# Second attention of a decoder layer: reciprocal and scaling of P moved from GpSimd to VectorE

**Profile.** One profiled execution on the slowest core, in us unless ns is written; L12 is line 12 of the kernel. 1 busy time (PEld: TensorE's weight loads), 2 busy tenths in 40 slices (PEclk: granted clock), 3 DMA queues, 4 the chain that ended last, 5 costly groups with the idle time before them and its releaser, 6 DMA issues.

```text
span 911.3 us, 12096 instructions
## 1 busy us (share of the span) xinstructions
PE 730.6 (80%) x4431; PEld 469.0 (51%) x4431; DVE 444.4 (49%) x1020; ACT 319.6 (35%) x672; POOL 270.3 (30%) x280
## 2 busy tenths in 40 slices
PE   3768788986778999887899986888797569999940
PEld 1524233344534556744555665677686436666620
DVE  4587665547675345777544434445523422222114
ACT  1265444523313662312566311555530012222210
POOL 5130000017322334207632214656522131111034
PEclk8789999997888999988899996999997769999985
DMA  9500003200000000000000006000034221111023
GB/s 306 183 14 3 9 3 141 79 16 24 6 3 1 3 2 1 13 1 26 1 4 2 1 0 208 24 0 1 1 139 163 80 59 47 47 42 40 24 63 98
DMA packets 33081, 42.70 MB, mean 47 GB/s; under 512 B 3872, under 2 KB 26016, under 8 KB 32768
## 3 DMA queue, kind: packets, MB, share of 16 engines
q1 hardware_dynamic: 30240, 34.36, 11.1%
q0 software_dynamic: 2640, 7.21, 2.6%
q10 hardware_dynamic: 144, 0.36, 0.1%
HBM read 26.98 MB, written 14.55 MB: 46 GB/s over the span
## 4 chain that ended last, share of the span: by engine, by line
PE 57%; DVE 20%; ACT 9%; POOL 6%; issue 5%; DMA 2%; DVEq 0%; POOLq 0%; SPq 0%; ACTq 0%
PE psS L1038 9%; DVE negmX L1140 5%; PE psK L958 5%; PE psK L1056 4%; PE psK L904 3%; PE psA L811 3%; PE psS L760 2%; ACT P3Y L1613 2%; PE psS L705 2%; PE psK L941 2%; PE psS L757 2%; POOL yg L1771 2%; PE psS L958 2%; PE psS L730 2%; PE psS L799 1%
## 5 line engine op out<-in xcount | busy, mean ns | idle before, releaser
L1038 PE MATMUL psS<-ew,xeT 128*128 x184 | 85.8, 610 | 0.6 <-issue 0.6
L1140 DVE TENSOR_REDUCE negmX<-psS 128x4 f32<-128x1024 f32 (+1 forms) x62 | 73.7, 1218 | 8.3 <-PE psS L760 7.7
L1538 ACT ACTIVATE PTX<-psS 128x1024 f32<-128x1024 f32 x66 | 65.8, 1042 | 25.2 <-PE psS L786 24.4
L1729 POOL TENSOR_TENSOR rbY<-rbY,rope3s 128x512 f32<-128x512 f32 x30 | 38.2, 1272 | 98.0 <-ACT rbY L1601 98.0
L1461 DVE TENSOR_TENSOR hid<-sil,psS 128x512 f32<-128x512 f32 x23 | 15.8, 687 | 102.7 <-PE psS L1038 97.8
L1737 POOL TENSOR_TENSOR rc3Y<-sm3Y,neg 128x4 f32<-128x4 f32 x24 | 24.3, 1012 | 121.5 <-ACT P3Y L1613 121.5
L1613 ACT ACTIVATE P3Y<-psK,mx3Y 128x128 f32<-128x128 f32 x84 | 34.2, 419 | 61.0 <-DVE mx3Y L1310 61.0
L1038 PEld LDWEIGHTS psS<-ew,xeT 128*128 128x128 f32 x184 | 35.9, 196 | 36.6 <-issue 35.6
L904 PE MATMUL psK<-nTY,wq 128*128 128x256 f32 x160 | 46.0, 439 | 2.4 <-ACT P3Y L1613 2.4
L1717 POOL TENSOR_TENSOR rstd<-var,neghalf 128x2 f32<-128x2 f32 x8 | 5.6, 704 | 141.4 <-DVE var L1208 141.2
L1763 POOL DMA_INDIRECT xg<-xs_dram,gidx x23 | 21.8, 947 | 83.7 <-PE psA L1025 80.3
(11 more groups left out here) (441 smaller groups left out, 1651.7 us busy)
## 6 DMA issues: line engine op xcount, KB each, us to landing
ew<-in_e SPq DMA_DIRECT2D x24, 512.0 KB, 7.3
xs_dram<-zrow SPq DMA_DIRECT2D x1, 8192.0 KB, 26.5
y_dram<-ysb SPq DMA_DIRECT2D x23, 128.0 KB, 1.7
wq<-in_w3q SPq DMA_DIRECT2D x1, 2048.0 KB, 10.0
wo<-in_w3o SPq DMA_DIRECT2D x1, 2048.0 KB, 8.2
out<-acc SPq DMA_DIRECT2D x8, 128.0 KB, 1.8
xTsX<-in_xT SPq DMA_DIRECT2D x3, 256.0 KB, 2.7
xsX<-in_x SPq DMA_DIRECT2D x3, 256.0 KB, 2.9
```

What stands on the lines that cost most here:

```text
L1038: last = mm(psS[:, i % 2, lo // 2:lo // 2 + F], xeT[:, i % 2, k * P:(k + 1) * P], w[:, lo + k * F:lo + (k + 1) * F], start=(k == 0), stop= ...
L1140: empty(v.tensor_reduce(fr(b).negm[:, half, t, :, s, j:j + pairs], two(banks.of(name)).rearrange("p (a j k) -> p a j k", a=2, j=pairs), AX ...
L1538: empty(a_.activation(F.PT[:, (3 * g + c) % PTN, :], two(banks.of(name)), ACT.Exp, scale=HD1 ** -0.5), name)
L1729: p_.tensor_tensor(S.rb[:, i], S.rb[:, i], rope3s[:, 1, :].unsqueeze(1).broadcast_to([P, 2, T]), ALU.mult)\
```

**Timings so far.**

| what | value |
|---|---|
| median of three runs | 912.88 us |
| profiled execution, its own time | 913.04 us |
| span of the profile | 911.3 us |
| busy TensorE / VectorE / ScalarE / GpSimd | 730.6 / 444.4 / 319.6 / 270.3 us |
| chain that ended last, by engine | TensorE 57%, VectorE 20%, ScalarE 9%, GpSimd 6% |
| 280 to 345 us (first `attention13`): TensorE / VectorE / GpSimd busy, of 65 us | 60.92 / 26.76 / 18.36 us |
| 570 to 620 us (`last_two`): the same, of 50 us | 43.88 / 26.53 / 29.87 us |
| 620 to 665 us (`last_two`): the same, of 45 us | 38.23 / 22.95 / 26.31 us |
| GpSimd per round and sequence: reciprocal, first and second product (medians, Y) | 1007, 612, 1039 ns |

**Computes.**

```python
q, k = apply_rope((x @ wq) as 16 heads of 128), apply_rope((x @ wk) as 4 heads of 128)
scores = einsum('bqhd,bkhd->bhqk', q, repeat(k, 4)) / sqrt(128)
scores = where(causal, scores, finfo.min)
probs = softmax(scores, axis=-1)          # exp(s - max) * (1 / sum)
out = einsum('bhqk,bkhd->bqhd', probs, repeat(v, 4)) @ wo
```

**Modification.** The three operations leave GpSimd's part of step `e3`. A new step `n3` does them on VectorE, with `reciprocal` in place of the power of -1. Its place in ORDER differs from that of `e3`: in `attention13` it comes one round later, just ahead of the next `s3`; in `rounds3` it comes in the same round, between `p3` and `pv3`.

```diff
@@ attention13
-        values3 = k_(k, ("pv3", g - 2)) if g > 1 else []
+        values3 = (k_(k, ("pv3", g - 2)) if g > 1 else []) + (k_(k, ("n3", g - 1)) if g else [])
@@ rounds3
-             (k_(b, ("p3", c + 4)) if c + 4 < NP3 else []) + (k_(b, ("pv3", c - 1)) if 0 < c <= NC3 else [])) for c in range(NC3 + 1)]
+             (k_(b, ("p3", c + 4)) if c + 4 < NP3 else []) + (k_(b, ("n3", c)) if c < NC3 else []) + (k_(b, ("pv3", c - 1)) if 0 < c <= NC3 else [])) for c in range(NC3 + 1)]
@@ VectorE
+            def normalise3(b, c):
+                S, i = bk(b), c % 2
+                for a in range(2):
+                    banks.wait_emptied(dve, (b, "s3", 2 * c + a))
+                link(v.reciprocal(S.rc3[:, i, :], S.sm3[:, i, :]))
+                v.tensor_tensor(S.P3[:, i, :, 0:P], S.P3[:, i, :, 0:P], S.rc3[:, i, 0:2].unsqueeze(2).broadcast_to([P, 2, P]), ALU.mult)
+                v.tensor_tensor(S.P3[:, i, :, P:384], S.P3[:, i, :, P:384], S.rc3[:, i, 2:4].unsqueeze(2).broadcast_to([P, 2, T]),
+                                ALU.mult).then_inc(norm3[b], 1)
...
+                elif step == "n3":
+                    normalise3(b, n)
@@ GpSimd
-                elif step == "e3":
-                    for a in range(2):
-                        banks.wait_emptied(pool, (b, "s3", 2 * n + a))
-                    p_.tensor_tensor(S.rc3[:, i, :], S.sm3[:, i, :], neg1[:], ALU.pow).then_inc(rec3, 1)
-                    recs[0] += 1
-                    pool.wait_ge(rec3, recs[0])
-                    p_.tensor_tensor(S.P3[:, i, :, 0:P], ..., ALU.mult)
-                    p_.tensor_tensor(S.P3[:, i, :, P:384], ..., ALU.mult).then_inc(norm3[b], 1)
```

More of the change, by code:

```diff
@@ L561, in decoder_kernel @@
         max3 = [sem(f"max3_{b}") for b in range(B)]
-        rec3 = sem("rec3")
         norm3 = [sem(f"norm3_{b}") for b in range(B)]
@@ L1717, in front @@
                     p_.tensor_tensor(rstd[:], var[:], neghalf[:], ALU.pow).then_inc(rstd_ready, 1)
-            recs = [0]
             def back(b, step, n):
@@ L1733, in back @@
                     p_.tensor_tensor(S.QK3[:, 2 * n:2 * n + 2, :], S.ra[:, i], S.rb[:, i], ALU.add).then_inc(summed3[b], 1)
-                elif step == "e3":
-                    for a in range(2):
-                        banks.wait_emptied(pool, (b, "s3", 2 * n + a))
-                    p_.tensor_tensor(S.rc3[:, i, :], S.sm3[:, i, :], neg1[:], ALU.pow).then_inc(rec3, 1)
-                    recs[0] += 1
-                    pool.wait_ge(rec3, recs[0])
-                    p_.tensor_tensor(S.P3[:, i, :, 0:P], S.P3[:, i, :, 0:P], S.rc3[:, i, 0:2].unsqueeze(2).broadcast_to([P, 2, P]), ALU.mult)
-                    p_.tensor_tensor(S.P3[:, i, :, P:384], S.P3[:, i, :, P:384], S.rc3[:, i, 2:4].unsqueeze(2).broadcast_to([P, 2, T]),
-                                     ALU.mult).then_inc(norm3[b], 1)
                 elif step == "scatter":
```

**Forecast.** The prediction took TensorE as the limit in `attention13` and a loop through ScalarE and VectorE in `last_two`. Its terms 4 + 7 + 2 = 13 us, taken as +11 after absorption, gave 924 us, range 914 to 934.

**Outcome.** New time over old: 1.0333, so slower.

The changed kernel takes 944.69 us, the median of five runs (940.03 to 945.41), against 912.71 us for five runs of the kernel before. The ratio is 1.0333, with a 95% interval of 1.0306 to 1.036: slower by 3.3%, or 32.0 us between the two medians. The profiled execution is the quickest of the five, 940.03 us; its span is 938.3 us, 27.0 more than the 911.3 of before. The other four had a lower mean granted clock (0.889 to 0.893 against its 0.895).

What follows compares the result with a forecast made beforehand.

Steps and rivals of the forecast that it cites:

- GpSimd's scaling was nowhere on the way to the end: All rounds: GpSimd's 2.66 us per round of reciprocal and products is off the critical path, so removal gains little directly.
- a scaling takes 1.25 us of VectorE: VectorE's new step: reciprocal 0.25 us, products 0.61 and about 0.35, with the link 1.25 us, 32 times, 40 us.
- the rounds beside the first attention cost nearly nothing: In `attention13` TensorE is the limit, and the new step fits the 1.31 us VectorE idles ahead of the maxima.
- TensorE waits after the last such round, +4: End of `attention13`: transposes wait for V's copy-out and the scaling, about 2 us in two places, +4 us.
- a full round of sequences 2 and 3 costs +1.7 net, four +7: In `last_two`: +2.5 us, perhaps 0.7 beside GpSimd, 1.3 given back; about +1.7 in each of four rounds, +7.
- the rounds without a rotation of Y, and the first and last rounds, add some +2: In `last_two`: without Y's rotation only X's scaling counts; these and the first and last rounds add some +2 us.
- a part of such delays is absorbed where TensorE is behind: Whole kernel: delays summing to 13 us are partly absorbed where TensorE is behind, so +11 us was taken.

**Why the prediction was wrong.**

The forecast was 924 us (914 to 934), slower; the kernel took 944.69 us, slower by 32 where 11 were forecast. The direction and the place were right, the size was not.

**The main cause.** The scaling of P was put on VectorE behind raY, the first product of the rotation of the same sequence (Y stands for sequence 2 here, X for sequence 3). There it stands on the loop that sets each round in which the two sequences run beside each other. With the identical instructions of these two sequences moved ahead of that product, into VectorE's 5.27 us of idle time, the kernel took 914.93 us instead of 944.69. So VectorE's added 38.5 us of work did not cost the time; its place did.

**That GpSimd's scaling was nowhere on the way to the end: right for the rounds in which two stages overlap, wrong for one.** In the first round of sequence 2, which runs alone, the chain of the kernel before has its reciprocal and both products, 571.08 to 573.78 us. Taking them away did not help, as the new step stands there behind raY and then meets GpSimd's rotation: from the end of the exponentials to the start of the transposes it is 4.5 us after, 2.9 before.

**That a scaling takes 1.25 us of VectorE: right.** It took 1.15 to 1.24 us alone, and 38.5 us in all against 40. Two prices in it were off and made up for each other: 0.61 us for a product of 512 columns was its piece on the chain, the instruction takes 0.68, and the reciprocal of 4 columns takes 0.17, where 0.25 was that of 16.

**That the rounds beside the first attention cost nearly nothing: right.** The distance between the traces stays at -0.2 us through the rounds of one such stage and at +1.8 through the other; the step took 1.22 us of the 1.31 idle.

**That TensorE waits after the last such round, +4: right in kind, perhaps small in size.** The wait in the trace is 1.93 us, as forecast about 2; before it was 0.46. Matmuls behind it ran at 1.2 GHz in this execution (sixteen took 6.59 us instead of 4.90), but not behind the same wait in two other kernels (4.90). The profile has 3.9 us up to the first round of sequence 2. With only this part of the change in the kernel it took 918.37 us, 6.7 more than before (0.4 to 1.1%); its trace has 2.3 us up to that round.

**That a full round of sequences 2 and 3 costs +1.7 net, four +7: nearly right.** They cost +1.1, +2.5, +2.4 and +2.4, together 8.4 us. The estimate for GpSimd at work beside the new step was 0.7 us; the trace shows 1.3, as the products of Y took 0.69 and 1.75 us where those of X took 0.43 and 0.68. A product of VectorE with both inputs in SBUF that started 0.07 us behind a GpSimd sum of 1.26 us took 1.75 us and ended 0.56 us after it. The Trainium skill, page "SBUF — State Buffer", section "Who interferes with whom", has a VectorE instruction with two SBUF inputs contend with a GpSimd instruction that reads SBUF, and its section "Summary: rules for kernel authors" has the second of the two blocked until the first finishes. The trace agrees nearly: the rest of that sum, 1.19 us, and the 0.68 of the product alone would be 1.87 us, and it took 1.75. With GpSimd's rotation of sequence 2 cut to a sixteenth (the rest left out) the long product was 0.68 us and the kernel 931.35 us.

**That the rounds without a rotation of Y, and the first and last rounds, add some +2: this is the step that failed.** They cost 16.1 us: 9.2 us up to the third round, and 6.9 us in the two late ones. Slow matmuls are 9.7 of it, the longer way through VectorE the other 6.4, already three times the forecast. I had looked at the full rounds, which repeat, and gave the irregular ones a guess. In the first two the scaling of Y stands between raY and everything that TensorE needs next, and nothing there is given back by X: in the second of them 2.5 us of the shift lie between raY and the end of the copy-out. The late ones pay for X's scaling, 1.2 us each, as forecast, and for slow matmuls; with only sequence 3's scaling put back on GpSimd their cost fell from 6.9 to 1.7 us and the time to 931.77 us.

**That a part of such delays is absorbed where TensorE is behind: the reverse.** I took 2 us off the sum for it. TensorE absorbed none of them in this stage, it paid twice: matmuls ran at 1.2 GHz behind waits, in four places 9.7 us more than before (eight matmuls with V took 5.57 instead of 3.44 us, the sixteen for K of sequence 3 took 6.28 instead of 3.70, twice eight projections 3.28 instead of 1.74). No term of the prediction had the clock. With small products filling five of the waits, and the places of the scaling untouched, the kernel took 938.42 us instead of 944.69 (ratio to the kernel before 1.0198 to 1.0307, against 1.0306 to 1.036).

Between the profiles, 27.0 us apart, 3.9 us arise up to the first round of sequence 2 and 23.1 from there to the experts (9.2 + 8.4 + 6.9, less 1.4 regained later). Of those 23.1, 9.7 are slow matmuls; the other 13.4 are VectorE's longer way through the rounds, less the 1.4. The profiled execution was 4.7 us quicker than the median; the other executions had 0.002 to 0.006 less of mean granted clock, which is the likely cause of that difference, though no trace of them shows where.

**What stays open.** The split of the 13.4 us between the stretched products and the plain added work is summed from rows, not timed by itself. The clock falls in other places from run to run: with the scaling of sequences 2 and 3 back on GpSimd, this stage exactly as before the change, the kernel still fell 1.8 us behind between its second and third round and 1.7 in the first late round, both with slow matmuls. So it is not settled how much of the 9.7 us the new step brought about, and single terms below 2 us from one trace are uncertain. That the waits matter is shown by the run that filled them: it lost 1.8 us between the second and third round where the changed kernel lost 6.7.

**What to carry to other kernels.**

When work moves to an engine that is idle half the time, the idle share does not say whether it is free; look for the gap in the order of that engine's queue, and put the work into it. Here the same three instructions cost 32 us as the change placed them, 3 us once those of sequences 2 and 3 stood ahead of the rotation, and nothing, or a gain of 0.3%, once the last one of each stage was moved forward as well. Cost the first and the last rounds of a pipelined stage from their own rows, and reckon with a wait of the matmul engine that costs more than its length.

**What the runs showed of the hardware.**

- A VectorE product from SBUF that started 0.06 to 0.07 us behind a GpSimd product or sum of 1.27 us took 1.47 us (256 columns, 0.42 alone) or 1.75 us (512 columns, 0.68 alone). GpSimd's operation kept its 1.26 to 1.27 us. VectorE's product with one input in PSUM stayed at 0.69 us beside GpSimd.
- The reciprocal of 4 columns took 0.17 us on VectorE; the power of -1 took 1.01 us on GpSimd.
- TensorE's clock fell after waits of 1.3 to 1.9 us that came close together. In the kernel before, behind waits of 1.87 and 1.31 us (566 to 570 us), scores ran at half speed (two products of 256 columns 1.06 us instead of 0.60) and the transposes at 573.83 us at full speed again. In the changed kernel, behind 1.71 and 1.31 us, the scores slowed the same way, a wait of 2.42 us followed, and most of the matmuls with V behind it still took 1.06 us each instead of 0.59. Between 568 and 579 us TensorE was busy for 5.97 of 11 us. With small products in the waits of 1.71 and 2.42 us, scores and matmuls with V all ran at full speed. The stretches by time, of the kernel after (us, then busy us of each engine, granted clock, DMA):

```profile
568.00:579.00 11.00, 5.97 (x30) 4.21 (x29) 7.04 (x14) 2.88 (x10) 5.33 (x5) 0.81 0.00 0
579.00:592.00 13.00, 10.15 (x30) 6.35 (x30) 4.45 (x9) 4.79 (x14) 2.33 (x2) 0.76 0.00 0
```

- A single wait did not always bring it: behind 1.93 us the same sixteen matmuls took 6.59 us in one execution and 4.90 in those of two other kernels, and behind 2.93 us the eight projections took 3.28 us in the changed kernel and 1.74 in the one before. Shortly ahead of those 2.93 us TensorE had also waited 0.55 and 1.06 us in the changed kernel, and not in the one before.
- Idle matmul time can be worth filling: 49 added products of constants in five waits took the ratio to the kernel before from 1.0333 (1.0306 to 1.036) to 1.0253 (1.0198 to 1.0307).
